# Scaling and turning work moved beside the experts, and PSUM banks split four and two instead of three and three, in a fused attention, expert and recurrence kernel

## The chip, the cores and the metric

The kernel runs on one core of one Trainium2 chip. The metric is device time in microseconds (us) from start to end of one execution. All data is float32 at input and output.

## The reference

The layer is computed on x of shape 4 x 1024 x 256 (4096 tokens):

```
xn = layernorm(x)
s  = causal_attention(xn)            # 16 heads of 16, q, k, v and output projection 256 x 256
g  = silu(moe(xn))                   # 8 experts, top 2, capacity int(1.25 * 4096 / 8) = 640 rows each, F = 1024
x  = x + s * g
xn = layernorm(x)
s  = recurrence(xn)                  # h_t = -exp(log_A) * h_(t-1) + (xn @ W_in + b_in) * B_vec;  h @ C + xn * D
g  = silu(gated_mlp(xn))             # three int32 matrices, scaled by 1/127, hidden width 768
x  = x + s * g
```

An expert's rows are silu(rows @ wg) * (rows @ wu) @ wd, weighted by the router.

## The kernel before, in words

The program is four blocks one after another, with a barrier of all engines between them.

**Project** makes queries, keys, values and the routing. It ends about 230 us into the span.

**Attend** (lines 679 to 1036) works in 16 units: 4 batch rows times 4 groups of four heads. A unit has 12 steps, one for each pair of a 512-query half and a block of 128 keys. A block below the diagonal has all 512 query columns, and the four on the diagonal have 512, 384, 256 and 128, so the widths of the 12 steps are 512, 384, 256, 128, then five times 512, then 384, 256, 128. In each step TensorE does, in this order, for h = 0 to 3: a *transposed tile* of the scores of head h (L912, keys on partitions) and one *row tile* (L874) of a later unit, whose only purpose is the maximum of each row. After the third pair, and before the fourth, it multiplies the probabilities of the step two earlier with the values (L893, eight instructions, called V here). ScalarE takes the exponential of every transposed tile into SBUF (L955), and VectorE the maximum of every row tile (L980, L984). PSUM has eight banks: three for row tiles, three for transposed tiles, one for the output and one small one. The waits that go with the banks are

```
pe.wait_ge(max_done, PRIME + u * NTILE + t - NSCORE + 1)       # L870, before row tile t
pe.wait_ge(exp_done, PRIME + u * 4 * NS + m - NTURNED + 1)     # L911, before transposed tile m
```

so that with NTURNED banks, transposed tile m waits for the exponential of tile m - NTURNED. TensorE's queue is in order, and so is ScalarE's: its exponentials follow each other tile by tile. Twice in a unit, ahead of the exponentials of steps 2 and 6, ScalarE also copies the output bank (L949). In the last batch row it also splits eight pieces of the first experts' weights (L964), and GpSimd sends rows of xn to the experts' queues by indirect DMA (L820). The attention's output, not yet divided by the sum of its weights, goes to DRAM as attn_t, and the sums as weight_sums.

**Experts** (lines 1049 to 1375) runs eight experts. Each has 16 gate and up steps and then five tiles of the down product; weights are loaded one expert ahead by SP's queue, split by ScalarE and VectorE into a high and a low part. In the first expert VectorE takes the reciprocal of the weight sums, and SP stores it as shares_t. Beside the last expert the three integer matrices and three square ones of the next block are loaded (load_next, L1162), scaled on GpSimd (L1192, three instructions), and turned by TensorE in 18 groups spread over all 16 steps (beside, L1118; turn_next, L1197). The first group comes right after step 0.

**Finish** (lines 1378 to 1907) first makes the output projection of the attention for eight chunks of 512 tokens. For each chunk SP loads attn_t and, by two broadcasting DMAs, the shares (load_attn, L1511); GpSimd multiplies them (scale_attn, L1579); ScalarE and VectorE split the product (attn_hi, attn_lo); TensorE projects it (L1610), and ScalarE keeps the result (L1686). GpSimd's queue holds, in order, scaling 0, eight gathers of expert answers (L1561), scalings 1 to 3, eight gathers, scalings 4 to 7. ScalarE's queue begins with the exponential of log_A, which waits for four small loads. TensorE waits for all eight projections before it turns the normalised rows of chunk 0. Then follow eight chunks of recurrence and gated MLP.

Of the kernel before, what the change touches and what calls it, by code (L numbers as in the profile page):

```python
# [646 lines left out]
NSCORE = 3  # L647
NTURNED = 3
# [27 lines left out]
EARLY = 20  # L676


def build_attend(nc, g, wg, wu):
# [3 lines left out]
    with ExitStack() as ctx:  # L683
# [51 lines left out]
        out_kept = [sem(f"out_kept{n}") for n in range(2)]  # L735
        LOADS = 2 * len(TERMS) + 1
        MAXSTEPS = 6
        KEPT = 16 * 2 * 4
# [19 lines left out]
        with nc.Block() as block:  # L758
            @block.sync
            def _(sp):  # L760
# [47 lines left out]
                for qc in range(2):  # L808
                    sp.wait_ge(out_kept[qc], PRIME + KEPT * B * QUADS)
# [125 lines left out]
            def _(act):  # L935
# [4 lines left out]
                def slot(i, k):  # L940
# [4 lines left out]
                    if s in COPY_OUT and exists(i, unit - COPY_OUT[s]):  # L945
                        half = COPY_OUT[s]
                        act.wait_ge(pv_done, PRIME + u * NS + (0 if half else TPC))
                        act.wait_ge(out_kept[half], PRIME + KEPT * (u - half))
# [92 lines left out]
GU = FC * NHALF  # L1041

# [6 lines left out]
def build_experts(nc, g, wg, wu, wd, squares, integers):  # L1049
# [3 lines left out]
    with ExitStack() as ctx:  # L1053
# [48 lines left out]
        next_lo = sem("next_lo")  # L1102
        sums_in = sem("sums_in")
        sums_turned = sem("sums_turned")
# [27 lines left out]
        with nc.Block() as block:  # L1132
            @block.sync
            def _(sp):
# [5 lines left out]

                def load_queue(e):
# [28 lines left out]
                def first():  # L1170
                    sp.dma_start(raw[2][:, :].rearrange("p (c f) -> p c f", c=FC),
                                 wd[0].rearrange("(c p) f -> p c f", p=P)).then_inc(raw_in[2], 16)
                    sp.dma_start(sums[:, :], g.weight_sums.rearrange("h (a t) -> (h a) t", a=P // H)).then_inc(sums_in, 16)

                pairs(sp, first, body)
                sp.wait_ge(sums_out, PRIME + 16)
# [4 lines left out]
            def _(pool):  # L1181
# [4 lines left out]
                for m in range(2):  # L1186
                    pool.sem_inc(raw_in[m], 16)
                    pool.sem_inc(whi_done[m], 1)
                    pool.sem_inc(wlo_done[m], 1)
                for m in range(MATS):  # L1190
# [187 lines left out]
def build_finish(nc, g, x, b_in, log_A, B_vec, Dv, out):  # L1378
# [4 lines left out]
    with ExitStack() as ctx:  # L1383
# [41 lines left out]
        state = two("state", [P, KC, CHUNK])  # L1425
# [10 lines left out]
        shares = two("shares", [P, KC, CHUNK])  # L1436
# [15 lines left out]
        attn_scaled = sem("attn_scaled")  # L1452
# [52 lines left out]
        with nc.Block() as block:  # L1505
            @block.sync
            def _(sp):
# [3 lines left out]
                def load_attn(n, s):  # L1511
                    sp.wait_ge(alo_done, PRIME + n - 1)
                    sp.dma_start(attn[s][:, :, :], g.attn_t[:, rows_of(n)].rearrange("(c p) t -> p c t", p=P)).then_inc(attn_in[s], 16)
                    for c in range(KC):
                        heads = g.shares[c * P // DH:(c + 1) * P // DH, rows_of(n)]
                        sp.dma_start(shares[s][:, c, :], heads.unsqueeze(1).broadcast_to([P // DH, DH, CHUNK])).then_inc(attn_in[s], 16)
# [13 lines left out]
                def first():  # L1530
                    load_attn(0, 0)
                    load_attn(1, 1)
# [426 lines left out]
```

## Time and profile before

| what | value |
|---|---|
| median of three runs | 1414.5 us (1412.37 to 1417.4) |
| the profiled execution's own time | 1413.78 us |
| its span, first to last instruction | 1412.0 us |
| TensorE busy, by the profile | 1234.5 us, 87% |
| VectorE, ScalarE, GpSimd busy | 995.5, 699.1, 358.9 us |
| mean granted TensorE clock | 0.924 of full |

Matmuls are pipelined and their ends are modelled, so a busy share near 100% does not say that TensorE issues at its peak. The start of a matmul in the timeline is the more telling number. An idle time in square brackets is that of the engine just ahead of the row, with what ended it.

### The profile page before, as it was taken

What the parts mean: (1) busy time and instruction counts of PE and PEld (TensorE: products, weight loads), DVE (VectorE), ACT (ScalarE), POOL (GpSimd) and SP (SyncE); (2) the same over time, 40 slices, a digit from 0 to 9 for tenths busy, and PEclk for the clock granted to TensorE, in tenths of its full rate; (3) what the DMA queues carried; (4) which work ended last, traced back from release to release, by engine and by line L of the source; (5) the groups of instructions that cost most, each with busy time, mean ns of one, the idle gap of its engine ahead of it and who ended that gap; (6) DMA issues with size and microseconds to landing.
All of it is one profiled execution on the core that took longest, in us unless ns stands there. A gap on an engine that the chain in (4) does not pass through costs nothing. (4 is left out here: it accounts for less than half of the span.)

```text
span 1412.0 us, 22937 instructions
## 1 busy us (share of the span) xinstructions
PE 1234.5 (87%) x8011; PEld 871.7 (62%) x8011; DVE 995.5 (71%) x2544; ACT 699.1 (50%) x1462; POOL 358.9 (25%) x386
## 2 busy tenths in 40 slices
PE   6777557999999999998699999999792579999998
PEld 5666312333333333332599999999792568888887
DVE  7799877999999999881356455564451368888873
ACT  3355303777877777878345445554341323333332
POOL 1066370122112112685000000000304444444110
PEclk7599856999999999999799999999896789999999
DMA  8068797445654664512403333133305612222100
GB/s 293 2 159 177 150 167 149 66 63 80 89 79 64 91 93 63 92 54 65 150 24 119 120 127 112 41 111 120 108 12 163 180 42 61 60 68 71 42 15 31
DMA packets 107316, 133.27 MB, mean 94 GB/s; under 512 B 30580, under 2 KB 77366, under 8 KB 107200
## 3 DMA queue, kind: packets, MB, share of 16 engines
q1 hardware_dynamic: 100576, 117.36, 36.4%
q0 software_dynamic: 6144, 13.65, 3.7%
q10 hardware_dynamic: 480, 0.79, 0.4%
q8 instruction: 64, 1.05, 0.3%
q14 instruction: 52, 0.43, 0.1%
HBM read 89.53 MB, written 44.96 MB: 95 GB/s over the span
## 5 line engine op out<-in xcount | busy, mean ns | idle before, releaser
L955 ACT ACTIVATE probs<-scoreT 128x512 f32<-128x512 f32 (+3 forms) x768 | 326.3, 496 | 116.3 <-PE scoreT L912 111.0
L874 PE MATMUL score<-kst,qst 96*128 96x512 bf16 (+3 forms) x768 | 252.3, 345 | 28.7 <-DMA vst<-v_rows 22.6
L980 DVE CUSTOM_DVE_ANT_0 score<-score,queue 128x512 f32<-128x512 f32 (+3 forms) x512 | 246.3, 507 | 42.5 <-PE score L874 36.1
L912 PE MATMUL scoreT<-qst,kst 99*128 99x512 bf16 (+3 forms) x768 | 239.1, 333 | 11.2 <-issue 6.9
L912 PEld LDWEIGHTS scoreT<-qst,kst 99*128 99x128 bf16 x768 | 73.3, 98 | 195.9 <-ACT probs L955 139.7
L984 DVE TENSOR_REDUCE rowmax<-score 128x1 f32<-128x512 f32 x256 | 175.6, 686 | 7.7 <-PE score L874 7.6
L893 PE MATMUL outps<-probs,vst 128*17 128x512 f32 (+3 forms) x1536 | 162.0, 494 | 4.3 <-POOL probs L840 2.8
L840 POOL TENSOR_SCALAR_AFFINE_SELECT probs<-probs 128x512 f32<-128x512 f32 x128 | 81.7, 638 | 320.5 <-ACT probs L955 320.4
L874 PEld LDWEIGHTS score<-kst,qst 96*128 96x128 bf16 x768 | 75.9, 99 | 90.3 <-DMA vst<-v_rows 23.1
L1286 ACT CAST hhi<-hidden 128x320 fp32r<-128x320 f32 x128 | 59.0, 461 | 125.4 <-DVE hidden L1341 125.4
L1345 DVE TENSOR_TENSOR hlo<-hidden,hhi 128x320 fp32r<-128x320 f32 x128 | 65.2, 509 | 76.4 <-ACT hhi L1286 76.4
L1341 DVE TENSOR_TENSOR hidden<-act_out,ups 128x320 f32<-128x320 f32 x128 | 62.4, 487 | 63.6 <-ACT act_out L1282 40.3
L107 PE MATMUL yps<-split,fhhi 128*128 128x256 f32 x224 | 66.7, 298 | 39.7 <-DVE fhlo L1768 37.5
L1192 POOL TENSOR_SCALAR fresh<-fresh 128x1536 f32<-128x1536 int32 x2 | 8.2, 4094 | 332.2 <-DMA fresh<-in_L_attn_Wout 332.2
L980 DVE DVE_READ_ACCUMULATOR2_ANT rowmax<- 128x1 f32 x512 | 72.7, 142 | 0.0
L1713 ACT CAST fhhi<-fhidden 128x512 fp32r<-128x512 f32 x48 | 29.8, 621 | 86.3 <-DVE fhidden L1845 86.3
L107 PEld LDWEIGHTS yps<-split,fhhi 128*128 128x128 f32 x224 | 45.8, 204 | 41.4 <-DVE fhlo L1768 38.4
L1561 POOL DMA_INDIRECT answer<-answers,index x64 | 64.1, 1002 | 23.5 <-issue 17.1
L820 POOL DMA_INDIRECT queues<-xn_all,slots x64 | 63.0, 984 | 15.7 <-issue 13.6
L108 PE MATMUL yps<-split,fhlo 128*128 128x256 f32 x224 | 65.9, 294 | 0.0
L109 PE MATMUL yps<-split,fhhi 128*128 128x256 f32 x224 | 65.8, 294 | 0.0
L893 PEld LDWEIGHTS outps<-probs,vst 128*17 128x17 f32 x1536 | 25.9, 95 | 64.4 <-ACT probs L955 49.6
(279 smaller groups left out, 3207.7 us busy)
## 6 DMA issues: line engine op xcount, KB each, us to landing
qk_parts<-parts SPq DMA_DIRECT2D x32, 384.0 KB, 2.8
qst<-qk_parts SPq DMA_DIRECT2D x96, 128.0 KB, 7.3
kst<-qk_parts SPq DMA_DIRECT2D x90, 128.0 KB, 7.9
fresh<-in_L_ffn_wg SPq DMA_DIRECT2D x8, 1024.0 KB, 7.3
fresh<-in_L_ffn_wu SPq DMA_DIRECT2D x8, 1024.0 KB, 9.5
raw<-in_L_ffn_wd SPq DMA_DIRECT2D x8, 1024.0 KB, 11.5
queues<-zeros SPq DMA_DIRECT2D x10, 512.0 KB, 7.5
queue<-queues SPq DMA_DIRECT2D x8, 640.0 KB, 4.8
```

Of the source, the lines that this page charges most:

```text
L107: nc.tensor.matmul(out, left[0], right[0], start=first, stop=False)
L108: nc.tensor.matmul(out, left[1], right[0], start=False, stop=False)
L109: return nc.tensor.matmul(out, left[0], right[1], start=False, stop=last)
L840: nc.gpsimd.affine_select(out=tile, in_=tile, compare_op=ALU.is_ge, fill=0.0, base=0, pattern=[[0, 4], [1, P]], channel_multiplier=-1).the ...
L874: nc.tensor.matmul(bank[:, 0:width], qst[q][0:STACK, h, qt * P:(qt + 1) * P], kst[q][0:STACK, h, k0:k0 + width], start=True, stop=True).th ...
L893: mm = nc.tensor.matmul(outps[32 * h:32 * h + VW, off:BANK], vst[q][:, j, h * VW:(h + 1) * VW], probs[s % 3][:, h, off:BANK], start=j == 0 ...
L912: nc.tensor.matmul(scoreT[m % NTURNED][:, off:BANK], kst[q][:, h, j * P:(j + 1) * P], qst[q][:, h, qc * BANK + off:(qc + 1) * BANK], start ...
L955: nc.scalar.activation(probs[s % 3][:, h, off:BANK], scoreT[m % NTURNED][:, off:BANK], ACT.Exp).then_inc(exp_done, 1)
L980: nc.vector.tensor_tensor_reduce(out=bank, in0=bank, in1=causal[:, BANK - width:BANK], scale=1.0, scalar=-3e38, op0=ALU.add, op1=ALU.max, ...
L984: nc.vector.tensor_reduce(top, bank, AX.X, ALU.max).then_inc(max_done, 1)
L1345: nc.vector.tensor_tensor(hlo[:, f, cols], hidden[n % 2][:, :], hhi[:, f, cols].bitcast(F32), ALU.subtract).then_inc(hlo_done, 1)
L1561: nc.gpsimd.indirect_dma_start(answer[k][s][:, t, :], None, g.answers, bass.IndirectOffsetOnAxis(ap=index[s][:, k, t:t + 1], axis=0)).then ...
```

## The change

In attend, NSCORE goes from 3 to 4 and NTURNED from 3 to 2: four banks for row tiles, two for transposed tiles. In experts, the scaling of the attention moves in: beside each expert e, SP loads chunk e of attn_t and its shares, GpSimd multiplies them in place, and SP stores the product back to attn_t. Two chunks (tokens 0 to 1023) stay in SBUF in the state tensors that finish now shares. Finish loads only attn_t, and only for chunks 2 to 7. The turning of the next matrices is spread over the last 11 steps of the last expert and not over all 16, and SP's wait for the stores of attn_t moves from the end of attend into experts, behind its first load.

```diff
-NSCORE = 3
-NTURNED = 3
+NSCORE = 4
+NTURNED = 2
...
-                for qc in range(2):
-                    sp.wait_ge(out_kept[qc], PRIME + KEPT * B * QUADS)
...
+NEXT_STEPS = 11
+SCALE_ORDER = [2, 3, 4, 5, 6, 7, 0, 1]
...
         def beside(n):
-            return range(len(groups) * n // GU, len(groups) * (n + 1) // GU)
+            n -= GU - NEXT_STEPS
+            return range(len(groups) * n // NEXT_STEPS, len(groups) * (n + 1) // NEXT_STEPS) if n >= 0 else range(0)
...
+                def load_attn(j):
+                    if j >= 2:
+                        sp.wait_ge(attn_out[j % 2], PRIME + 16 * (j // 2))
+                    sp.dma_start(g.state[j % 2][:, :, :], g.attn_t[:, tokens(j)].rearrange("(c p) t -> p c t", p=P)).then_inc(attn_in[j % 2], 16)
+                    for c in range(KC):
+                        heads = g.shares[c * P // DH:(c + 1) * P // DH, tokens(j)]
+                        sp.dma_start(shares[j % 2][:, c, :], heads.unsqueeze(1).broadcast_to([P // DH, DH, CHUNK])).then_inc(attn_in[j % 2], 16)
+
+                def keep_attn(j):
+                    sp.wait_ge(attn_scaled, PRIME + j + 1)
+                    sp.dma_start(g.attn_t[:, tokens(j)].rearrange("(c p) t -> p c t", p=P), g.state[j % 2][:, :, :]).then_inc(attn_out[j % 2], 16)
...
+                    if not more:
+                        load_next()
                     if e == 0:
                         sp.wait_ge(sums_turned, PRIME + 1)
                         sp.dma_start(g.shares.rearrange("h (a t) -> (h a) t", a=P // H), sums[:, :]).then_inc(sums_out, 16)
-                    if not more:
-                        load_next()
+                        sp.wait_ge(sums_out, PRIME + 16)
+                    if e >= 1 and e - 1 < 2 * B - 2:
+                        keep_attn(e - 1)
+                    load_attn(e)
...
+                for j in range(2 * B - 1):
+                    scale_attn(j)
                 for m in range(MATS):
                     pool.wait_ge(raw_in[m], PRIME + 16 * (E + 2))
                     nc.gpsimd.tensor_scalar(raw[m][:, 0:WHOLE], raw[m][:, 0:WHOLE].bitcast(I32), SCALE, None,
                                             ALU.mult).then_inc(scaled_done, 1)
+                scale_attn(2 * B - 1)
...
-                    load_attn(0, 0)
-                    load_attn(1, 1)
                     load_x(0, 0)
...
                 def first():
-                    scale_attn(0, 0, 0)
                     gather(0, 0, 0)
-                    scale_attn(1, 1, 0)
-                    scale_attn(2, 0, 1)
                     nc.gpsimd.memset(rstd_power[:, :], -0.5).then_inc(power_set, 1)
                     pool.wait_ge(power_set, PRIME + 1)
-                    scale_attn(3, 1, 1)
                     gather(1, 1, 0)
-                    for n in range(B, 2 * B):
-                        scale_attn(n, n % 2, n // 2)
```

## Rows read from the trace of the kernel before

**Rows 1.** Two stretches, attend and experts: busy us, clock, DMA share, GB/s.
```profile
300.00:350.00 50.00, 49.68 (x352) 16.81 (x351) 45.99 (x157) 38.83 (x94) 8.88 (x14) 1.00 0.52 74
...
850.00:900.00 50.00, 50.00 (x370) 49.99 (x369) 27.58 (x47) 24.22 (x53) 0.00 (x0) 1.00 0.26 90
```

**Rows 2.** Who waited for whom: us in total, times, longest.
```profile
PEld scoreT L912 <- ACT probs L955: 139.7, 266, 1.7
```

**Rows 3.** One ScalarE instruction of every unit, first and last start.
```profile
L938 ACT COPY maxturned<-small x11: 270/270/270, 283.1 to 558.5; 96x128 bf16<-96x128 bf16 x11
```

**Rows 4.** Timeline of TensorE, steps 7 and 8 of unit 6.
```profile
416.54 0.39 PE L912 MATMUL scoreT<-qst,kst 99*128 99x512 bf16 x1
...
417.62 0.39 PE L912 MATMUL scoreT<-qst,kst 99*128 99x512 bf16 x1
...
418.16 1.05 PE L893 MATMUL outps<-probs,vst 128*17 128x512 f32 x8
419.15 0.39 PE L912 MATMUL scoreT<-qst,kst 99*128 99x512 bf16 x1
```

**Rows 5.** Timeline of ScalarE, the same place.
```profile
416.97 2.06 ACT L955 ACTIVATE probs<-scoreT 128x512 f32<-128x512 f32 x4 [0.61 <-PE scoreT L912]
```

**Rows 6.** Groups by line and shape, 300 to 550 us.
```profile
L955 ACT ACTIVATE probs<-scoreT 128x512 f32<-128x512 f32 x221 | 116.2, 602 | 18.7 <-PE scoreT L912 16.7
...
L955 ACT ACTIVATE probs<-scoreT 128x384 f32<-128x384 f32 x72 | 32.6, 496 | 6.6 <-PE scoreT L912 5.6
...
L955 ACT ACTIVATE probs<-scoreT 128x256 f32<-128x256 f32 x72 | 23.9, 395 | 14.2 <-PE scoreT L912 14.2
...
L955 ACT ACTIVATE probs<-scoreT 128x128 f32<-128x128 f32 x72 | 17.6, 278 | 18.8 <-PE scoreT L912 18.8
...
L949 ACT COPY outT<-outps 128x512 f32<-128x512 f32 x19 | 11.0, 579 | 0.0
```

**Rows 7.** Timeline of TensorE in unit 15, which has no row tiles.
```profile
670.14 1.05 PE L893 MATMUL outps<-probs,vst 128*17 128x512 f32 x8
671.12 0.55 PE L912 MATMUL scoreT<-qst,kst 99*128 99x384 bf16 x3
...
674.16 0.84 PE L893 MATMUL outps<-probs,vst 128*17 128x384 f32 x8
674.93 0.23 PE L912 MATMUL scoreT<-qst,kst 99*128 99x128 bf16 x1
```

**Rows 8.** Timeline of SP's queue, from attend into experts.
```profile
680.64 0.28 SPq L792 DMA_DIRECT2D weight_sums<-outT  x1
682.30 0.40 SPq L1171 DMA_DIRECT2D raw<-in_L_ffn_wd  x1
```

**Rows 9.** Timeline of TensorE, GpSimd and VectorE in the last expert.
```profile
1001.54 0.31 PE L107 MATMUL gps<-qhi,whi 128*128 128x320 f32 x1
...
1003.16 0.31 PE L109 MATMUL ups<-qlo,whi 128*128 128x320 f32 x1
1012.64 0.69 PE L1202 MATMUL tps<-ident,fresh 128*128 128x128 f32 x2 [9.17 <-POOL fresh L1192]
...
1008.47 8.18 POOL L1192 TENSOR_SCALAR fresh<-fresh 128x1536 f32<-128x1536 int32 x2 [332.20 <-DMA fresh<-in_L_attn_Wout]
...
1017.62 2.57 DVE L1345 TENSOR_TENSOR hlo<-hidden,hhi 128x320 fp32r<-128x320 f32 x1 [0.60 <-ACT hhi L1286]
```

**Rows 10.** The chain of waits in the projections at finish's start.
```profile
1064.45 0.37 SPq L1513
...
1073.69 2.34 POOL state L1581
...
1143.23 1.02 ACT projected L1688
```

**Rows 11.** Timeline of ScalarE there, and the page's gathers.
```profile
1080.81 0.20 ACT L1736 ACTIVATE decay<-vecs 128x2 f32<-128x2 f32 x1 [16.17 <-DMA dmat<-in_L_attn_D]
...
L1561 POOL DMA_INDIRECT answer<-answers,index x64 | 64.1, 1002 | 23.5 <-issue 17.1
```

More of the change, by code:

```diff
@@ L676 @@
 EARLY = 20
+KEPT = 16 * 2 * 4
 def build_attend(nc, g, wg, wu):
@@ L734, in build_attend @@
         out_copied = sem("out_copied")
-        out_kept = [sem(f"out_kept{n}") for n in range(2)]
+        out_kept = g.out_kept
         LOADS = 2 * len(TERMS) + 1
         MAXSTEPS = 6
-        KEPT = 16 * 2 * 4
         def slots(eng, slot):
@@ L947, in slot @@
                         act.wait_ge(pv_done, PRIME + u * NS + (0 if half else TPC))
-                        act.wait_ge(out_kept[half], PRIME + KEPT * (u - half))
+                        if u > half:
+                            act.wait_ge(out_kept[half], KEPT * (u - half))
                         nc.scalar.copy(outT[half][:, :], outps[:, :]).then_inc(out_copied, 1)
@@ L1102, in build_experts @@
         next_lo = sem("next_lo")
+        shares = [sb(f"shares{n}", [P, KC, CHUNK]) for n in range(2)]
         sums_in = sem("sums_in")
+        attn_in = [sem(f"eattn_in{n}") for n in range(2)]
+        attn_scaled = sem("eattn_scaled")
+        attn_out = [sem(f"eattn_out{n}") for n in range(2)]
         sums_turned = sem("sums_turned")
@@ L1172, in first @@
                                  wd[0].rearrange("(c p) f -> p c f", p=P)).then_inc(raw_in[2], 16)
+                    for qc in range(2):
+                        sp.wait_ge(g.out_kept[qc], KEPT * B * QUADS)
                     sp.dma_start(sums[:, :], g.weight_sums.rearrange("h (a t) -> (h a) t", a=P // H)).then_inc(sums_in, 16)
                 pairs(sp, first, body)
-                sp.wait_ge(sums_out, PRIME + 16)
+                sp.wait_ge(attn_scaled, PRIME + 2 * B)
                 for n in range(2):
@@ L1189, in _, with scale_attn @@
                     pool.sem_inc(wlo_done[m], 1)
+                def scale_attn(j):
+                    pool.wait_ge(attn_in[j % 2], PRIME + 16 * (1 + KC) * (j // 2 + 1))
+                    nc.gpsimd.tensor_tensor(g.state[j % 2][:, :, :], g.state[j % 2][:, :, :], shares[j % 2][:, :, :],
+                                            ALU.mult).then_inc(attn_scaled, 1)
+                for j in range(2 * B - 1):
+                    scale_attn(j)
                 for m in range(MATS):
@@ L1424, in build_finish @@
         drive = sb("drive", [P, KC, CHUNK])
-        state = two("state", [P, KC, CHUNK])
+        state = g.state
         shi, slo = sb("shi", [P, KC, CHUNK], F32R), sb("slo", [P, KC, CHUNK], F32R)
@@ L1435, in build_finish @@
         attn = state
-        shares = two("shares", [P, KC, CHUNK])
         ahi, alo = [[part[:, s * KC:(s + 1) * KC, :] for s in range(2)] for part in (hhi, hlo)]
@@ L1451, in build_finish @@
         gate1_done = sem("gate1_done")
-        attn_scaled = sem("attn_scaled")
         ahi_done = sem("ahi_done")
@@ L1925, in build @@
         g.slots = ctx.enter_context(nc.sbuf_tensor("slots", [P, TOPK, NT], U32))
+        g.out_kept = [ctx.enter_context(nc.semaphore(f"out_kept{n}")) for n in range(2)]
         build_constants(nc, ctx, g)
@@ L1928, in build @@
         g.split = ctx.enter_context(nc.sbuf_tensor("split", [P, 2 * MATS, WCOLS], F32R))
-        with nc.sbuf_tensor("queue", [P, CT, D], F32) as g.queue:
-            with nc.sbuf_tensor("xn_all", [P, NT, D], F32) as g.xn_all:
-                build_project(nc, g, x, Wq, Wk, Wv, router_w)
-                build_attend(nc, g, wg, wu)
-            build_experts(nc, g, wg, wu, wd, (Wout.rearrange("h e d -> (h e) d"), W_in, C), (w_gate, w_up, w_down))
+        g.queue = ctx.enter_context(nc.sbuf_tensor("queue", [P, CT, D], F32))
+        with nc.sbuf_tensor("xn_all", [P, NT, D], F32) as g.xn_all:
+            build_project(nc, g, x, Wq, Wk, Wv, router_w)
+            build_attend(nc, g, wg, wu)
+        g.state = [ctx.enter_context(nc.sbuf_tensor(f"state{n}", [P, KC, CHUNK], F32)) for n in range(2)]
+        build_experts(nc, g, wg, wu, wd, (Wout.rearrange("h e d -> (h e) d"), W_in, C), (w_gate, w_up, w_down))
         build_finish(nc, g, x, b_in, log_A, B_vec, Dv, out)
```

11 lines of the change are left out of this document (4 added, 7 removed).

## The prediction

> **What bounds the kernel now.** TensorE is busy 87% of the span and VectorE 71%, but an average over stages with different limits settles nothing, so I went to each stage that the diff touches.
>
> In attend the stretch of 50 us [rows 1] shows TensorE's records covering 49.68 us, VectorE 45.99 (92%) and ScalarE 38.83 (78%). Read alone it says that VectorE or TensorE is the bound and that ScalarE has room. The waits say more: in the whole kernel the weight load of a transposed tile waited 266 times for an exponential, 139.7 us in all [rows 2]. So TensorE, full by its records, is often held by ScalarE. A unit takes (558.5 - 283.1) / 10 = 27.54 us [rows 3].
>
> The next view is the timeline. A loop is to be seen in it [rows 4, 5]. The fourth transposed tile of step 7 starts at 416.54; its exponential starts 0.43 later, at 416.97, and takes 0.60 [rows 6]. At 417.62, 0.05 after that, the third tile of step 8 starts: it is the one that waits for it, since with three banks tile 2 needs the bank of the last tile of the step before. Then a row tile, and V 0.54 later at 418.16, and behind V, 0.99 later, the fourth tile at 419.15. Lap: 0.43 + 0.60 + 0.05 + 0.54 + 0.99 = 2.61 us, and 419.15 - 416.54 = 2.61. The loop is closed: here neither engine has slack, though ScalarE is idle 0.61 us in it [rows 5] (that is TensorE's time for V).
>
> The same sum must hold elsewhere. A narrower tile takes 0.05 us less for each 128 columns it lacks (2.4 columns a ns at the granted clock of 1.00), V 0.21 less (0.98 at 512 columns, 674.93 - 674.16 = 0.77 at 384), the exponential 0.50, 0.40, 0.28 [rows 6]. In unit 15, without row tiles, V follows the third tile after its columns and 0.10 us. Two laps there: (0.37 + 0.50 + 0.05 + 0.21 + 0.98) + (0.32 + 0.40 + 0.05 + 0.16 + 0.77) = 3.81, and the trace has 674.93 - 671.12 = 3.81 [rows 7]. So I trust the loop with other numbers in it.
>
> The last expert: after step 0 TensorE stands 9.17 us for the scaled matrix, which GpSimd began to scale at 1008.47 when its DMA had landed [rows 9]. Finish: the first projection waits for shares and scaling, the last is kept at 1143.23, 78.8 us after SP's first issue [rows 10].
>
> **The banks.** With two, transposed tile 2 waits for exponential 0 of its own step, which ScalarE starts only when exponential 3 of the step before is through. The loop gains one exponential. Back to back four exponentials take 2.06 us [rows 5], so one more costs (2.06 - 0.60) / 3 = 0.49 at 512 columns, and likewise about 0.38, 0.28, 0.17 for the narrower. The wide lap becomes 2.61 + 0.49 = 3.10. Two further things enter, because exponential 0 is now in the loop. The copy of the output bank in front of it in steps 2 and 6, 0.58 us less the overlap of 0.11, adds 0.47 each. And in steps 0 and 4, wide behind a narrow one, exponential 0 waits for its own tile, not for ScalarE: the fourth tile of the narrow step, 0.2 us with a row tile, 0.48 to the exponential, 0.60, 0.05, 0.54, V 0.56, together 2.4. The laps of steps 0 to 11, each from its own widths and V's of two steps earlier: 2.46, 2.29, 3.08, 2.08, 2.41, 2.45, 3.56, 3.09, 3.09, 2.93, 2.61, 2.08. Sum 32.1 us, against 27.54: **+4.6 us a unit**.
>
> Do the four row banks give it back? Row tiles are off the new loop. VectorE needs 0.92 * 27.54 = 25.3 us a unit, well within 32.1, so a fourth bank has nothing left to relieve. If the loop were not there, the best they could give is TensorE's issue sum, 25.9 us (per unit 4608 x 4 columns each for the two kinds of tile at 2.4, 15.4; V 12 laps, 9.4; the 0.10 before V, 1.2).
>
> Units 0 to 13: 14 x 4.6 = 64. The eight weight pieces that ScalarE splits in the last batch row lie before an exponential 0 as well, 0.5 each: 4. Units 14 and 15 lose their row tiles and are held partly by GpSimd now: 4.5 for both. Less 1 for the start: **+71 us**, from 55 (a fifth of the added waits hidden) to 80.
>
> **Finish.** Removed: two loads with four broadcasts ahead of the small loads in SP's queue, from 1064.45 to 1068.1, and all eight scalings from GpSimd's (2.34 each, 18.7 in all) with their loads (the first scaling could start only at 1073.69) [rows 10]. The first split can start when the exponential of log_A has run: now 1080.81, after 16.17 us of waiting [rows 11]; then 3.6 earlier, 1077.2, at the latest, and 1070 if the small loads land faster without the broadcasts. I take 1073.5. GpSimd's first gathers then run from the start: eight at about 1.26 (1.00 and a pause of 0.3) [rows 11] and a landing, some 1081, and the answers are mixed before chunk 2 is split. From chunk 2 on a pair of chunks is a ring: load about 5, split on ScalarE 1.0, on VectorE 1.2, some waiting; 9 us a pair. Chunks 2 to 7 end at about 1081 + 27 = 1108, the last kept at 1110. Against 1143.23: **-33 us**, from -26 to -38. Everything behind is untouched.
>
> **Last expert.** A step is 12 matmuls, 11 of whose pitches take 1003.16 - 1001.54 = 1.62, so 1.76 [rows 9]. The first turned group now comes after step 5, at 1003.5 + 5 x 1.76 = 1012.3, when the first matrix is about scaled: the 9.17 us go, and what TensorE lost behind the stall, where two transposes took 0.69 us, as at the half clock: one step at that clock, 1.8. But something comes. While GpSimd works on SBUF, VectorE's subtraction of two SBUF operands stood: 2.57 us instead of 0.49 [rows 9]. Three scalings of 4.09 us back to back from 1008.47 now fall on steps 3 to 8, one step of which passes for each scaling rather than for each 1.76: 4.5 us lost. And two groups in one step, seven times instead of twice, wait for each other's split: about 3. Net **-4 us**, from -1 to -11.
>
> The row shows a subtraction that was 2.1 us longer than usual while GpSimd worked [rows 9]. The Trainium skill (SBUF — State Buffer, Who interferes with whom) says that a VectorE instruction with two SBUF inputs contends with a GpSimd instruction that reads SBUF. The trace agrees. The page has whoever comes second fully blocked; by that, each scaling would let through one step only, 3 x 4.09 - 3 x 1.76 = 7.0 us lost and not 4.5, and the sum would be 2.5 us higher.
>
> **The scaling beside the experts.** Seven multiplications of 2.34 us hold one such subtraction each. TensorE is two steps ahead, with about 1 us of slack, so each costs 0 to 1 us: **+2**, from 0 to 7. The transfers lie under the matmuls of each expert, in which the DMA engines are busy 26% of the time and VectorE and ScalarE about half [rows 1]; the stores of the first expert's rows come some 4 us later, and their two buffers cover that. If that cover were gone it would be 4 us, once.
>
> **Attend's end.** SP no longer waits for the last stores to land before the barrier: 682.30 - 680.92 [rows 8], **-1.4**.
>
> **Sum.** +71 - 33 - 4 + 2 - 1.4 = +34.6. On the profiled execution's own time of 1413.8 (1.8 above its span) that is 1448; the median of the runs shown lies 0.7 above that execution. I say 1448.
>
> **Rivals.**
>
> *Four row banks release the real bound.* If VectorE, at 92% [rows 1], is what paces a unit, the fourth row bank lets a unit fall to 25.9: 16 x -1.6 = -26, with -36 from the rest, 1352. For it: VectorE's share. Against it: the closed laps. It decides if the transposed side costs under 36 / 16 = 2.3 us a unit; then the kernel is faster. Chance 0.09.
>
> *Half the added wait is hidden*, because only the wide steps are really a loop and the others have slack: five laps of 0.49, +2.4 a unit, +38 in all against -36: 1416, no change. The narrow laps of unit 15 [rows 7] speak against it. Chance 0.09, half of it below, half within or little above.
>
> *The clock falls as well.* TensorE waits more: it would issue for 25.9 of 32.1 us. The granted clock is 1.00 in attend [rows 1], and waits of half a microsecond are already there, so I expect 1.00. If every unit had one stretch at 1.2 GHz, V in it would take 1 us more: 16 more, 1464. Chance 0.08.
>
> *The move does not do what it says*, the projections being held by something else (gathers, loads of attn_t), and saves 12 of 33: 1469. Chance 0.08.
>
> **How the numbers follow.** The forecast 0.66; its own range, from its bounds taken apart (58 to 78 against 30 to 44), 1428 to 1462. The range to give: the case of no change and the fast one lie below and hold under 0.2, and the slow ones are nearly taken in: 1421 to 1468. 0.3%, 4 us, is about what a measurement can tell here. Faster 0.14, same 0.05, slower 0.81.
>
> **What would show it.** A unit of 32.1 us by the copy of row maxima, wide laps of 3.10 us between the fourth tiles, each third tile starting 0.05 after an exponential 0; VectorE near 80% in attend; ScalarE's exponentials unchanged in length. Last expert: no stall after step 0, subtractions of up to 4 us beside the scalings. Finish: last projection kept some 46 us after SP's first issue, not 78.8. Wrong would be: a unit below 30 us, or a third tile that starts before exponential 0 has ended.

## The result, and the profile after

| what | before | changed |
|---|---|---|
| median | 1414.88 us (4 runs) | 1463.87 us (4 runs, 1457.41 to 1467.21) |
| span of the profiled execution | 1412.0 us | 1463.2 us |
| mean granted TensorE clock | 0.924 | 0.954 |

The ratio is 1.0341, with a 95% interval of 1.03 to 1.0381. The kernel is slower by 49 us. The forecast was 1448 with a range of 1421 to 1468: the sign and the mechanism of the banks were right, and the sum was 15.9 us too low.

First the page's line of busy times, and behind it the two stretches that answer to [rows 1].

```profile
PE 1264.0 (86%) x8011; PEld 849.1 (58%) x8011; DVE 1020.5 (70%) x2544; ACT 717.0 (49%) x1462; POOL 360.1 (25%) x386
```
```profile
300.00:350.00 50.00, 45.47 (x303) 12.48 (x303) 40.66 (x131) 35.24 (x80) 7.62 (x12) 1.00 0.60 78
...
850.00:900.00 50.00, 49.86 (x374) 49.59 (x373) 30.25 (x44) 24.53 (x50) 2.41 (x1) 1.00 0.37 127
```

In attend VectorE fell from 92% to 81% and ScalarE from 78% to 70%, at the same clock of 1.00, and TensorE too covers less. No engine is busier, and the stage takes longer: the signature of a wait, not of work. The table of waits names it, beside [rows 2].

```profile
PEld scoreT L910 <- ACT probs L954: 293.1, 516, 1.4
...
ACT probs L954 <- PE scoreT L910: 163.0, 223, 17.4
...
DVE score L979 <- PE score L872: 69.6, 133, 8.1
```

The last two of these in the kernel before:

```profile
ACT probs L955 <- PE scoreT L912: 111.0, 158, 14.9
...
DVE score L980 <- PE score L874: 36.1, 64, 8.0
```

TensorE waited for an exponential 516 times and 293.1 us instead of 266 times and 139.7. In turn ScalarE waited 163.0 us for transposed tiles instead of 111.0: each waits for the other, which is what a closed loop looks like from its two sides. VectorE too waited longer for its row tiles, 69.6 us instead of 36.1. The row that answers to [rows 3] gives a unit of (614.5 - 292.9) / 10 = 32.16 us; the forecast was 32.1.

```profile
L936 ACT COPY maxturned<-small x11: 252/253/253, 292.9 to 614.5; 96x128 bf16<-96x128 bf16 x11
```

The timelines of TensorE and of ScalarE at steps 6 and 7 of unit 6 show one wide lap, beside [rows 4, 5].

```profile
445.66 0.39 PE L910 MATMUL scoreT<-qst,kst 99*128 99x512 bf16 x1
...
446.74 0.39 PE L910 MATMUL scoreT<-qst,kst 99*128 99x512 bf16 x1
...
447.23 0.39 PE L910 MATMUL scoreT<-qst,kst 99*128 99x512 bf16 x1
...
447.77 1.05 PE L891 MATMUL outps<-probs,vst 128*17 128x512 f32 x8
448.75 0.39 PE L910 MATMUL scoreT<-qst,kst 99*128 99x512 bf16 x1
```
```profile
446.09 2.17 ACT L954 ACTIVATE probs<-scoreT 128x512 f32<-128x512 f32 x4 [0.93 <-PE scoreT L910]
```

The exponential of the fourth tile starts at 446.09, 0.43 after its matmul, and ends at 446.69 (0.60, [rows 6]); tile 1 starts at 446.74, 0.05 behind it. Exponential 0 of the same step ends 0.49 later, and tile 2 starts at 447.23. V starts at 447.77 and the next fourth tile at 448.75. The lap is 448.75 - 445.66 = 3.09 us, against the 3.10 worked out from the trace of before. ScalarE's idle time in a lap grew from 0.61 to 0.93.

The starts of the fourth tiles give all twelve laps of unit 6 in both traces, in us, each under the step whose fourth tile ends it:

| step | 0 | 1 | 2 | 3 | 4 | 5 | 6 | 7 | 8 | 9 | 10 | 11 | sum |
|---|---|---|---|---|---|---|---|---|---|---|---|---|---|
| before | 2.08 | 1.91 | 2.47 | 2.26 | 2.09 | 1.96 | 2.67 | 2.67 | 2.60 | 2.58 | 2.34 | 1.91 | 27.55 |
| changed | 2.46 | 2.29 | 3.10 | 2.09 | 2.40 | 2.45 | 3.58 | 3.09 | 3.09 | 2.93 | 2.61 | 2.08 | 32.17 |

Where the 51.2 us between the two spans lie, each from the first starts and last ends in the two traces (us). The forecast of +71 is for the first two rows together:

| stretch | before | changed | difference | forecast |
|---|---|---|---|---|
| start of the kernel to the first transposed tile | 231.97 | 234.28 | +2.3 | 0 |
| from there to the last output copy's end | 445.5 | 518.6 | +73.1 | +71 |
| to the first transposes in experts | 7.50 | 7.42 | -0.1 | -1.4 |
| first silu of expert 0 to that of expert 7 | 310.2 | 312.9 | +2.7 | +2 |
| first silu of expert 7 to its last rows | 58.53 | 55.81 | -2.7 | -4 |
| SP's first load in finish to the first transposes | 79.84 | 54.34 | -25.5 | -33 |
| the rest, with the barriers | | | +1.3 | 0 |

In finish [rows 10] are answered by these, of SP's queue and of ScalarE: the first load, the exponential of log_A, then the projections of chunks 2 and 7 being kept.

```profile
1139.96 0.38 SPq L1551 DMA_DIRECT2D fresh<-in_L_attn_x  x1
```
```profile
1146.77 0.20 ACT L1756 ACTIVATE decay<-vecs 128x2 f32<-128x2 f32 x1 [6.78 <-DMA dmat<-in_L_attn_D]
...
1168.80 1.02 ACT L1708 COPY projected<-yps 128x1024 f32<-128x1024 f32 x1 [9.10 <-PE yps L109]
...
1193.24 1.01 ACT L1708 COPY projected<-up_bank 128x1024 f32<-128x1024 f32 x1 [6.02 <-PE up_bank L109]
```

The start was early, as forecast: log_A's exponential 6.81 us after SP's first load, where it had been 16.36. The last projection was kept 53.3 us after that load. The forecast said 46. ScalarE waited 9.10 us for projection 2, and VectorE's timeline says why:

```profile
1148.01 2.36 DVE L1788 TENSOR_TENSOR fhlo<-state,fhhi 128x1024 fp32r<-128x1024 f32 x2 [0.80 <-ACT fhhi L1704]
1150.29 0.17 DVE L1774 COPY share<-weights 128x8 f32<-128x8 f32 x1
1158.84 1.22 DVE L1778 TENSOR_SCALAR answer<-answer,share 128x256 f32<-128x256 f32 x4 [8.38 <-DMA answer<-answers,index]
1160.10 2.04 DVE L1782 SCALAR_TENSOR_TENSOR answer<-answer,share 128x256 f32<-128x256 f32 x4
1162.06 2.35 DVE L1788 TENSOR_TENSOR fhlo<-state,fhhi 128x1024 fp32r<-128x1024 f32 x2
```

Behind the splits of chunks 0 and 1 VectorE's queue holds the mixing of the first answers. It stood 8.38 us for the gathers to land, and the low parts of chunks 2 and 3 came only at 1162.06. TensorE stood 5.63 us for that low part, and when it began again its granted clock was 0.50, by its timeline and the windows of this stretch:

```profile
1163.34 0.58 PE L107 MATMUL yps<-split,fhhi 128*128 128x256 f32 x1 [5.63 <-DVE fhlo L1788]
```
```profile
1142.00:1154.00 12.00, 4.70 (x22) 4.71 (x23) 2.65 (x4) 2.08 (x3) 8.85 (x11) 0.50 0.75 209
1155.00:1161.00 6.00, 2.70 (x23) 2.50 (x22) 2.09 (x6) 3.75 (x4) 4.73 (x5) 1.00 0.72 137
1162.00:1168.00 6.00, 4.66 (x22) 4.67 (x23) 2.42 (x3) 0.00 (x0) 2.74 (x3) 0.50 0.72 207
```

### The profile page after: what moved, and what is told of

Its sections match the earlier page's. It is cut to its first block and busy times, and to the rows that moved or that the text cites. A ratio compares the mean times of both kernels' runs of the same rounds, so it can differ in the third digit from the quotient of the medians.

```text
span 1463.2 us, 22947 instructions
## 1 busy us (share of the span) xinstructions
PE 1264.0 (86%) x8011; PEld 849.1 (58%) x8011; DVE 1020.5 (70%) x2544; ACT 717.0 (49%) x1462; POOL 360.1 (25%) x386
## 5 line engine op out<-in xcount | busy, mean ns | idle before, releaser
L954 ACT ACTIVATE probs<-scoreT 128x512 f32<-128x512 f32 (+3 forms) x768 | 344.4, 491 | 173.6 <-PE scoreT L910 163.0
L910 PE MATMUL scoreT<-qst,kst 99*128 99x512 bf16 (+3 forms) x768 | 245.7, 337 | 61.3 <-ACT probs L954 30.9
L979 DVE CUSTOM_DVE_ANT_0 score<-score,queue 128x512 f32<-128x512 f32 (+3 forms) x512 | 247.6, 504 | 72.8 <-PE score L872 69.6
L910 PEld LDWEIGHTS scoreT<-qst,kst 99*128 99x128 bf16 x768 | 72.8, 97 | 326.6 <-ACT probs L954 293.1
L1381 DVE TENSOR_TENSOR hlo<-hidden,hhi 128x320 fp32r<-128x320 f32 x128 | 81.9, 640 | 76.3 <-ACT hhi L1322 76.3
L872 PEld LDWEIGHTS score<-kst,qst 96*128 96x128 bf16 x768 | 76.6, 100 | 51.2 <-DMA vst<-v_rows 23.1
L1377 DVE TENSOR_TENSOR hidden<-act_out,ups 128x320 f32<-128x320 f32 x128 | 62.2, 486 | 56.1 <-ACT act_out L1318 34.6
L1220 POOL TENSOR_TENSOR state<-state,shares 128x1024 f32<-128x1024 f32 x8 | 19.2, 2404 | 289.4 <-DMA shares<-shares_t 289.4
```

What stands on the lines that cost most here:

```text
L872: nc.tensor.matmul(bank[:, 0:width], qst[q][0:STACK, h, qt * P:(qt + 1) * P], kst[q][0:STACK, h, k0:k0 + width], start=True, stop=True).th ...
L910: nc.tensor.matmul(scoreT[m % NTURNED][:, off:BANK], kst[q][:, h, j * P:(j + 1) * P], qst[q][:, h, qc * BANK + off:(qc + 1) * BANK], start ...
L954: nc.scalar.activation(probs[s % 3][:, h, off:BANK], scoreT[m % NTURNED][:, off:BANK], ACT.Exp).then_inc(exp_done, 1)
L979: nc.vector.tensor_tensor_reduce(out=bank, in0=bank, in1=causal[:, BANK - width:BANK], scale=1.0, scalar=-3e38, op0=ALU.add, op1=ALU.max, ...
L1381: nc.vector.tensor_tensor(hlo[:, f, cols], hidden[n % 2][:, :], hhi[:, f, cols].bitcast(F32), ALU.subtract).then_inc(hlo_done, 1)
```

## The experiments

Each kernel is one edit away from the kernel before, from the changed kernel or from the fastest one so far, as said with it. The ratio is always to runs of the kernel before on the same chip. In the changed kernel attend's lines are numbered two lower (L910 is L912 of before).

### The two halves of the change by themselves

The banks alone, on the kernel before:

```diff
-NSCORE = 3
-NTURNED = 3
+NSCORE = 4
+NTURNED = 2
```

> The kernel before with four row banks and two transposed banks, and nothing of the move. The loop theory (exponential 0 enters the lap) gives a unit of 32.2 us and some +75 us: 1490. If the four row banks gave something back in this kernel without the move, it would lie below 1475. If part of the 51 us of the whole change were a cost of the move, it would lie below 1466.

The move alone, the changed kernel with three and three banks:

```diff
-NSCORE = 4
-NTURNED = 2
+NSCORE = 3
+NTURNED = 3
```

> The changed kernel with three and three banks again, so the move alone. The loop theory gives units of 27.54 us again and, with what the changed trace shows of the later stages (-25 in the projections, -3 in the last expert, +3 in the seven experts before), 1390. The prediction's own terms gave -36, that is 1379. The rival that the move pays nothing gives 1415.

Measured: the banks alone 1488.96 us against 1414.19, ratio 1.0541 (1.0515 to 1.0567), +75. The move alone 1391.3, ratio 0.9837 (0.9814 to 0.9859), -23. Together they make +52, near the +49 of the whole change, so the two halves hardly touch each other. Both came out within 2 us of what was expected. The row of the copy of row maxima, in the banks alone and then in the move alone:

```profile
L938 ACT COPY maxturned<-small x11: 252/253/253, 292.5 to 614.1; 96x128 bf16<-96x128 bf16 x11
```
```profile
L936 ACT COPY maxturned<-small x12: 270/270/270, 288.0 to 591.5; 96x128 bf16<-96x128 bf16 x12
```

(614.1 - 292.5) / 10 = 32.16 us, exactly the changed kernel's unit. In the move alone it is (591.5 - 288.0) / 11 = 27.59: ten units of 27.54 and one, the first of the last batch row, of 28.0, as in the kernel before. The whole loss is the banks', and the move is worth 23 us where 36 had been forecast for it.

### Is the fourth row bank worth anything?

```diff
 NSCORE = 3
-NTURNED = 3
+NTURNED = 2
```

This leaves one bank of PSUM unused.

> The kernel before with two transposed banks and still three row banks; one bank of PSUM stays unused. The loop theory has row tiles off the lap, so a unit of 32.2 us, 1490, the same as with four row banks within 5 us. If the fourth row bank relieves VectorE at all, this one is slower than the run with four and two by over 5 us.

Measured: 1494.32 us, ratio 1.057 (1.0535 to 1.0605).

```profile
L938 ACT COPY maxturned<-small x10: 252/253/253, 293.2 to 584.2; 96x128 bf16<-96x128 bf16 x10
```

(584.2 - 293.2) / 9 = 32.33 us. The missing transposed bank makes a unit 4.8 us longer, the fourth row bank gives 0.17 of that back, and 4.6 are left. So the rival of the four row banks is refuted for this change. By the medians the kernel is 5.4 us slower than the banks alone, just over the 5 that had been set as the sign that the fourth row bank relieves VectorE. The units account for some 3 of these (16 x 0.17 = 2.7); the profiled execution lost another 4.9 in the last unit, where its granted clock was 0.50 for 20 us (727.6 to 748.1). A fourth row bank beside three transposed ones would need nine banks with the two others, so what it would give there is not shown. The Trainium skill (Perfetto Trace Analysis, Matmuls) says that independent matmul groups should rotate through different PSUM banks, so that the evacuation of one overlaps the matmuls of the next. The 4.8 us for the third transposed bank agree. The number of banks in use alone did not decide: seven in this kernel and eight in the changed one differ by 0.17 us a unit, while eight shared three and three run a unit in 27.54.

### Is exponential 0 really in the lap?

If it is, so is the copy of the output bank that ScalarE does ahead of it in steps 2 and 6. The changed kernel, with that copy one place later:

```diff
-                    if s in COPY_OUT and exists(i, unit - COPY_OUT[s]):
+                    def copy_out():
...
+                    due = s in COPY_OUT and exists(i, unit - COPY_OUT[s])
...
+                            if h == 0 and due:
+                                copy_out()
```

> The changed kernel (four and two) with ScalarE's copy of the output bank issued behind exponential 0 of steps 2 and 6 rather than in front of it. If exponential 0 is in the lap, 0.47 us leaves the lap twice a unit: a unit of 31.2 us and 1449. If the lap gained something else than exponential 0 (an average shortage of ScalarE, say), the order of its work does not matter, and the time stays at 1464.

Measured: 1451.64 us, ratio 1.0251 (1.0229 to 1.0273), 12.2 us below the changed kernel's median. The same row:

```profile
L936 ACT COPY maxturned<-small x11: 252/252/252, 290.2 to 603.7; 96x128 bf16<-96x128 bf16 x11
```

(603.7 - 290.2) / 10 = 31.35 us, 0.81 below 32.16, where twice 0.47 had been forecast. By the starts of the fourth tiles in unit 6, the lap of step 6 fell from 3.58 to 3.12 us, that of step 2 only from 3.10 to 2.75, and the ten others stayed within 0.02. An instruction moved past one exponential, with no work taken away, gave the kernel back 12 us by the medians: with two banks ScalarE's order within a step is on the path. (The two profiled spans differ by only 5.6 us: in this one the granted clock was 0.50 from 712.1 to 732.6, and the last unit took 4.2 us longer.)

### The other way round: two row banks, four transposed

```diff
-NSCORE = 4
-NTURNED = 2
+NSCORE = 2
+NTURNED = 4
```

> The changed kernel with two row banks and four transposed banks. Reading the lap for the other side: with two banks row tile 2 waits for the maximum of row tile 0 of its step (0.46 us to start, 0.69 long), where TensorE reaches it after 0.66, and V stands behind it, so about 0.5 us would enter each wide lap: a unit of 30 to 33 us and 1430 to 1475. The rival that only the banks shared with ScalarE matter gives a unit between 25.9 and 27.5 us, 1365 to 1391.

Measured: 1483.44 us, ratio 1.0482 (1.0465 to 1.0499), a miss: slower than expected. The copy of row maxima, and the waits:

```profile
L936 ACT COPY maxturned<-small x10: 270/270/270, 305.8 to 608.9; 96x128 bf16<-96x128 bf16 x10
```
```profile
PEld score L872 <- DVE rowmax L979: 172.0, 331, 1.5
...
PEld scoreT L910 <- ACT probs L954: 91.9, 142, 1.3
```

(608.9 - 305.8) / 9 = 33.68 us. Now the row tiles are held by their maxima, 331 times, which the kernel before shows 53 times with 19.8 us. So with two banks the row side holds TensorE as the transposed side does with two. Three and three sits between two walls, +4.6 and +6.1 us a unit. The rival of the expectation, a faster unit, is refuted.

### What holds the projections

The move alone, with the mixing of the first answers behind the split of chunk 3 and not of chunk 1, in VectorE's queue:

```diff
                         attn_lo(n, n % 2)
-                        if n == 1:
+                        if n == 3:
                             mix(0, 0, 0)
```

> The move with three and three banks, and VectorE's mixing of the first gathered answers queued behind the split of chunk 3 rather than of chunk 1. If the gathers, landing 19 us into finish, hold chunks 2 and 3 through that place in VectorE's queue, projections 2 and 3 start some 6 us earlier, the stage shrinks by 4 to 6 us, and the time is 1386. If loads and splits pace the projections, it stays at 1391.

Measured: **1383.0 us** (1382.57 to 1386.49), ratio 0.9779 (0.9763 to 0.9795), the fastest kernel of this study and 31.8 us below the kernel before. VectorE's timeline in it, and behind it that of the move alone at the same place:

```profile
1080.73 1.22 DVE L1788 TENSOR_TENSOR fhlo<-state,fhhi 128x1024 fp32r<-128x1024 f32 x1 [6.44 <-ACT fhhi L1704]
1083.83 1.23 DVE L1788 TENSOR_TENSOR fhlo<-state,fhhi 128x1024 fp32r<-128x1024 f32 x1 [1.87 <-ACT fhhi L1704]
1084.97 0.16 DVE L1774 COPY share<-weights 128x8 f32<-128x8 f32 x1
1085.17 1.34 DVE L1778 TENSOR_SCALAR answer<-answer,share 128x256 f32<-128x256 f32 x4
```
```profile
1089.25 1.18 DVE L1778 TENSOR_SCALAR answer<-answer,share 128x256 f32<-128x256 f32 x4 [7.72 <-DMA answer<-answers,index]
```

The wait of 7.72 us is gone: VectorE came to the answers at 1085.17, 21.1 us after SP's first load, and did not wait for them. From SP's first load to the first transposes it is 1110.75 - 1064.04 = 46.7 us, against 1122.12 - 1070.64 = 51.5 in the move alone and 79.84 before. That is -33.1, once the mixing holds up no chunk. It was expected to shrink the stage by 4 to 6 us. In the three kernels further down that also have the late mixing the stretch is 46.6 to 46.8 us. In the six that have it early it is 51.0 to 55.3: 51.0 (the small scaling), 51.5 (the move alone), 54.3 (the changed kernel), 54.9 (two row banks), and 55.3 (the copy behind, and the 16 steps).

### What the last expert and the scalings cost

The move alone with the turning spread over all 16 steps again:

```diff
-NEXT_STEPS = 11
+NEXT_STEPS = 16
```

> The move with three and three banks, the turning spread over all 16 steps of the last expert as before. The stall of 9.2 us after step 0 comes back and the waits of VectorE beside the scalings go: the last expert is 2.7 to 4 us longer, 1394 to 1395. The theory that the stall was the whole price gives 11 us: 1402.

Measured: 1394.24 us, ratio 0.9858 (0.9837 to 0.9878), 2.9 above the move alone. The gate and up steps of the last expert took 43.65 us instead of 39.95, +3.7: the stall for the scaled matrix was back, with 12.1 us between the first silu and the second instead of 1.8. It is this stretch that shows it, and not the median: in the same trace finish is 3.8 us longer with the same code, and attend began 3.3 us earlier.

The move alone with GpSimd's eight multiplications cut down. This kernel leaves out the scaling of all but 8 of each chunk's 512 tokens; its transfers stay.

```diff
-                    nc.gpsimd.tensor_tensor(g.state[j % 2][:, :, :], g.state[j % 2][:, :, :], shares[j % 2][:, :, :],
+                    nc.gpsimd.tensor_tensor(g.state[j % 2][:, :, 0:8], g.state[j % 2][:, :, 0:8], shares[j % 2][:, :, 0:8],
```

> The move with three and three banks, GpSimd's eight multiplications cut to 8 of 512 tokens each; all transfers stay. This leaves most of the scaling out. If the 3 us that experts 0 to 6 lost come from VectorE standing beside the 2.34 us multiplications, they go: experts of 43.63 us again, 1388. If they come from the added transfers or from SP's queue, the time stays at 1391.

Measured: 1385.42 us, ratio 0.9792 (0.9773 to 0.981), 5.9 below the move alone and a little more than expected. From the first silu of expert 1 to that of expert 7 it takes 1004.46 - 742.70 = 261.76 us, six experts of 43.63, the figure of the kernel before; the move alone takes 1011.07 - 746.31 = 264.76. So 3.0 us of the scaling's price is GpSimd's work in SBUF, and the transfers beside the experts cost nothing that shows. The price varies: the same stretch is 262.8 to 265.2 us in the nine kernels that scale all of it, against 261.75 to 261.76 in this one and in the three that do not scale there. The other 2.9 us were not traced to a place: the profiled run of the move alone also began its experts 3.0 us later, as runs differ.

### Can the loop of three and three be opened?

Three kernels, each the fastest one with one edit. The first is a control: the copy behind exponential 0, as above, where by the theory of the lap exponential 0 is not in it and nothing should change:

> Three and three banks, the move, the later mixing, and ScalarE's output copy behind exponential 0: the control to the same edit at four and two banks. With three transposed banks exponential 0 is not in the lap, so the unit stays within 0.15 us of 27.54 and the time within 3 us of 1383. If the copy's place is worth its 0.8 us a unit whatever the banks, the unit is 26.7 us and the time 1370.

The other two try to shorten the lap: V behind the fourth pair of tiles, and last V between the fourth transposed tile and the fourth row tile:

```diff
-                        if h == 2 and s >= LAG and exists(i, unit):
+                        if h == 3 and s >= LAG and exists(i, unit):
                             values(u, q, s - LAG)
```

> Three and three banks, the move, the later mixing, and the product with the values (V) issued behind the fourth tiles of its step rather than in front of them. The lap theory: the fourth tile is no longer behind V, TensorE's issue sum of 25.9 us a unit and VectorE's 25.3 are what is left, a unit of 26 to 26.9 us and 1359 to 1374. The rival that VectorE's 92% paces the unit: no change beyond 0.3 us a unit, 1380 to 1383.

```diff
+                        if h == 3 and s >= LAG and exists(i, unit):
+                            values(u, q, s - LAG)
...
                         if tiles:
                             row_tile(i + ahead // QUADS, i * QUADS + ahead, ahead % QUADS, tiles.pop(0))
...
-                        if h == 2 and s >= LAG and exists(i, unit):
-                            values(u, q, s - LAG)
```

> As the kernel with the values last, but V stands between the fourth transposed tile and the fourth row tile. There the unit was 28.95 us because the fourth row tile, ahead of V, waited for the maximum of the first (0.06 us behind it in most steps). If that wait was the whole loss, the unit is now 26 to 27 us and the time 1360 to 1376. If VectorE's share paces the unit, its starvation behind V takes the gain back: 27.5 us or more and 1383 or more.

All three missed. Each is slower than the 1383.0 us they started from:

| kernel | median | ratio to before (95%) | unit, mean of 11 |
|---|---|---|---|
| copy behind, three and three | 1392.05 us | 0.9832 (0.9808 to 0.9857) | 28.32 us |
| V behind the fourth row tile | 1400.35 us | 0.988 (0.9859 to 0.9902) | 29.01 us |
| V before the fourth row tile | 1389.85 us | 0.9821 (0.9806 to 0.9837) | 28.25 us |

The units are worked out like the 27.59 of the move alone, from these rows, in the table's order, one kernel each:

```profile
L936 ACT COPY maxturned<-small x12: 272/273/273, 285.0 to 596.5; 96x128 bf16<-96x128 bf16 x12
```
```profile
L936 ACT COPY maxturned<-small x12: 252/253/253, 286.2 to 605.3; 96x128 bf16<-96x128 bf16 x12
```
```profile
L936 ACT COPY maxturned<-small x12: 252/253/253, 285.1 to 595.9; 96x128 bf16<-96x128 bf16 x12
```

In the first, V of the first block of a half writes the output bank that the copy empties. The copy came later, and V waited for it, by TensorE's timeline of that kernel:

```profile
474.99 1.05 PE L891 MATMUL outps<-probs,vst 128*17 128x512 f32 x8 [0.38 <-ACT outT L948]
```

Such waits for the copy came 19 times, 9.0 us in all, where the kernel before has 3 and 1.1. The same edit that gave 0.81 us a unit with two transposed banks took 0.73 with three: as nothing was gained for exponential 0, only the edit's harm is left.

The other two show their reason in the waits, first of V behind the fourth row tile, then of V before it:

```profile
PEld scoreT L910 <- ACT probs L954: 146.8, 293, 1.1
...
PEld score L872 <- DVE rowmax L979: 52.3, 159, 1.1
...
PEld score L872 <- DVE rowmax L983: 26.8, 77, 0.5
```
```profile
PEld score L872 <- DVE rowmax L979: 76.4, 187, 1.1
...
PEld score L872 <- DVE rowmax L983: 74.4, 104, 0.9
...
PEld scoreT L910 <- ACT probs L954: 49.8, 122, 1.1
```

In the kernel before, row tiles waited 34.4 us for maxima (19.8 and 14.6), and transposed tiles 139.7 for exponentials. With V last of all, both grew, to 79.1 and 146.8. With V before the fourth row tile, the waits for exponentials fell to 49.8 us, which the theory wanted, but the waits for maxima rose to 150.8: one wait was changed for another. This is the outcome that the last expectation had for a share of VectorE that paces the unit, 27.5 us or more and 1383 or more. A reading that fits, and is not shown: V after the third pair, where the kernel has it, gives both ScalarE and VectorE a microsecond in which to catch up, and neither place behind it serves both. Whether another order of the row tiles' widths would let V move was not tried.

## Why the prediction was right, and where it was not

**The loop and its lap: right.** It was closed from the trace of before [rows 4] and held in a stretch with other widths [rows 7]; with two banks it gave 3.10 us for a wide lap and 32.1 for a unit, and the trace has 3.09 and 32.16. Each of the twelve laps that it gave is within 0.02 us of the measured one. The banks alone and the copy behind exponential 0 show that the two banks, and that exponential, are the cause.

**The sum of the banks: +71 forecast, +75 measured** with what lies before the first tile. Units 14 and 15 were put at 4.5 for both; unit 14 alone took 4.6 longer (31.95 against 27.40) and the stretch behind it another 4.6. They have few row tiles or none, but the loop of the transposed tiles needs none, so it holds there too: their term should have been 9.2. In units 12 and 13, with their splits of weight pieces, the cost was 5.4 and 4.8 (33.47 and 34.76 against 28.02 and 29.93), so the splits cost about 1 there where 4 had been put for all eight. The first transposed tile came 2.3 us later, where 1 us less had been allowed for the start. That is within what this start varies by: in the seven other traces with three and three banks it lies between 232.7 and 236.5, all later than the 231.97 of the kernel before.

**The rival that half the added wait is hidden: refuted.** Not only the wide laps grew: of the twelve all did but that of step 3, the narrow last one from 1.91 to 2.08.

**The four row banks: refuted**, at 0.17 us a unit beside two transposed banks. The load of VectorE did not keep the unit from growing, and its share fell from 92% to 81%. The last two experiments add that the row side stands directly behind the exponentials, so the forecast's 25.9 us of issue was not reached by opening their loop alone.

**The clock: right.** The granted clock was 1.00 in attend from 240.1 us on (in the kernel before from 238.0) but for one stretch of 3.4 us (735.07 to 738.48) in its last unit, not one in every unit. The total came out at the 1464 of the rival that the clock falls, by coincidence: the 16 us of that rival are not in the trace.

**Finish, the term that was mis-sized: -33 forecast, -25.5 measured.** The last projection was kept 53.3 us after SP's first load, where the forecast's 1110 makes 45.6. The 7.7 us lie in three places. The eight gathers were issued by 1153.8 and had landed at 1158.84, 18.9 us after SP's first load; the forecast had 1081, 16.6 after it: 2.3. The step that failed is "the answers are mixed before chunk 2 is split": it counts the landing, but the mixing at no cost. The mixing took 3.2 us, from 1158.84 to 1162.06, and the split of chunk 2, of which ScalarE had begun the high part at 1155.73, stood behind it in VectorE's in-order queue. From there to the last copy it took 31.2 us, against 29: 2.2. That the first split began 6.9 us after the load, and not 9.1 as forecast, gave nothing back, since chunk 2 waited for the answers.

With the mixing two chunks later the stretch stood at the forecast's size. That is in part luck, as the forecast had assumed the early place. The changed kernel's stretch is 2.9 us longer still than that of the move alone (54.3 against 51.5), with the same code there. The banks are not what makes it so: the 16 steps, with three and three banks, have 55.3. The first answers landed 18.0 to 19.8 us after SP's first load in these six kernels, and the halved clock fell in other places; which of the two makes the difference is not settled.

**The last expert: -4 forecast, -2.7 measured.** The stall is gone, as forecast. GpSimd's three scalings start at 1087.29, and each of the three subtractions beside them takes about 3 us, against [rows 9]. GpSimd's and VectorE's timelines:

```profile
1087.29 8.17 POOL L1227 TENSOR_SCALAR fresh<-fresh 128x1536 f32<-128x1536 int32 x2 [29.30 <-DMA fresh<-in_L_attn_Wout]
1095.45 4.07 POOL L1227 TENSOR_SCALAR raw<-raw 128x1536 f32<-128x1536 int32 x1
```
```profile
1086.24 0.49 DVE L1381 TENSOR_TENSOR hlo<-hidden,hhi 128x320 fp32r<-128x320 f32 x1 [0.59 <-ACT hhi L1322]
...
1088.00 2.87 DVE L1381 TENSOR_TENSOR hlo<-hidden,hhi 128x320 fp32r<-128x320 f32 x1 [0.59 <-ACT hhi L1322]
...
1091.87 3.07 DVE L1381 TENSOR_TENSOR hlo<-hidden,hhi 128x320 fp32r<-128x320 f32 x1 [0.59 <-ACT hhi L1322]
...
1095.93 3.06 DVE L1381 TENSOR_TENSOR hlo<-hidden,hhi 128x320 fp32r<-128x320 f32 x1 [0.59 <-ACT hhi L1322]
```

One step passes for each scaling, 3.87 and 4.06 us apart, as the term said in words. Its size does not follow from them: one step for each scaling loses 3 x (4.09 - 1.76) = 7.0 us by the prediction's own figures, and not 4.5. The measured stretch, 1.3 us above the forecast, lies between the two, and a fourth instruction of GpSimd that the term leaves out, the last chunk's scaling from 1099.5 to 1101.9, held one more subtraction (1.90 us). Spreading the turning over 11 steps rather than 16 is worth 3.7 us in this stretch.

**The scaling beside the experts: +2 forecast, +2.7 measured**, and shown to be GpSimd's work and not the transfers.

**Attend's end: -1.4 forecast, -0.1 measured.** SP's queue no longer waits for the stores, and its next load still comes late, as the timeline of the queue shows beside [rows 8]:

```profile
755.29 0.28 SPq L792 DMA_DIRECT2D weight_sums<-outT  x1
757.28 0.40 SPq L1196 DMA_DIRECT2D raw<-in_L_ffn_wd  x1
```

SP had nothing left at 755.8, and the barrier was released at 757.2. The step that failed is that SP's wait was the last before the barrier by 1.4 us. The trace also holds the instructions with which the engines close a block, which the views leave out. GpSimd's, a DRAIN, took 5.73 us in both kernels: from 675.85 to 681.58 before, where SP's followed at 682.07, and from 751.30 to 757.03 in the changed one, where it was the last. So SP's wait was the last by 0.5 us only. From the end of the output copy to the release it went from 4.7 to 4.2 us, and the first transposes in experts, which wait for GpSimd's queue, came 0.4 later after the release.

**All together.** Measured less forecast is +7.5 in finish, +4.4 in attend with its start, +1.3 each in the last expert, at attend's end and in the rest, and +0.7 in the experts: 16.5 of the 16.6 us between +34.6 and +51.2. All six are of the same sign, so none hides another. With them the result lies 1.9 us above the upper bound that the prediction's own terms gave (1462), and inside the wider range.

## What to carry to other kernels

The number of banks between a producer and a consumer in two in-order queues decides which consumer instruction the producer's next one waits for; write down that lap in starts and ends, put the other number in, and compare it with the time the engines need, as busy shares alone point to the wrong engine. An instruction placed ahead of a transfer's landing in an in-order queue is priced by what stands behind it, so look for the one that waits longest and move it past the work that is ready. A tuned split may sit between two loops, and then opening one of them only shows the other.

## What the runs showed of the hardware

A VectorE subtraction of two SBUF operands that takes 0.49 us alone took 2.87 to 3.07 beside a GpSimd instruction of 4.07 to 4.10 on SBUF. The row that started at 1091.87 ended at 1094.94, before GpSimd's second scaling ended at 1095.46. The Trainium skill (SBUF — State Buffer, Who interferes with whom) calls the pair of SBUF ports that the two engines share an exclusive lock. The trace agrees in the main: the three were held for 2.4 to 2.6 us beyond their own 0.49, though each ended some 0.5 us before the recorded end of the GpSimd instruction, and a profile's spans of GpSimd are rough.

GpSimd's closing DRAIN at the end of attend took 5.73 us in each of the thirteen traces. In the changed kernel it was what the barrier waited for.

TensorE stood 5.63 us for the splits in finish, and its granted clock was 0.50 (1.2 GHz) at 1162 to 1168, where it had been 1.00 (2.4 GHz) from 1155 to 1161. In attend, with 516 waits of up to 1.4 us, it stayed at 1.00 from 240.1 us on but for the one stretch named above. The mean over the kernel was 0.950 to 0.958 in the four runs of the changed kernel, and 0.921 to 0.944 in nine runs of the kernel before.
